# A gathered-expert transformer block on eight cores: transposing the gathered rows by DMA on SyncE's queue, and laying the weights out by ring slot

### What does this kernel compute?

```python
xn = layernorm(x)                                   # x: 2048 x 1024 per core
c_q, c_kv = xn @ W_DQ + b, xn @ W_DKV + b           # width 32
q, k, v = up-projections of c_q and c_kv, 8 heads of 128 (+32 shared key columns)
attn = softmax(q @ k.T / sqrt(160)) @ v @ W_O + b_O

gates = sinkhorn(xn @ router_w.T / temp, 3 iterations)
topk_gates, topk_idx = top 2 of gates, normalized
g, p = relu(xn @ wg[e]), xn @ wp[e]                 # wg, wp: 8 x 1024 x 2048
out[e] = (g * p) @ wo[e]                            # wo: 8 x 2048 x 1024
y = x + attn + sum over the two experts of gate * out[e]
```

### What does the change do?

The five tiles of an expert's gathered rows are transposed by `dma_start_transpose` from `xsb` straight into `xT`, on SyncE's queue, after the last `up_rest` of the expert before (`t_r`) and the gathers (`xs0` to `xs4`). TensorE waits for `xta` (first two tiles) and `xtb` (the other three) in front of each expert; ScalarE waits for `xta` before it writes `rs`; the next gathers wait for both. The DMA puts column 128c + p of a row on partition p of block c, so all the tensors that pair with it (the first-stage transposes, the router's and the small weights, the up weights) take this order. The up and down weights come from the host as `wup` and `wdn`, one ring slot after the other, so that a partition of a slot is one run of 16 KB in place of four runs of 4 KB. Left out below: the names of semaphores, the plan of PSUM slots, the fallback path for overfull experts, which is not run on these inputs, and three slices `c:D:8` that become `c * 128:(c + 1) * 128`.

```diff
--- before.py
+++ after.py
...
@@ -367,16 +358,33 @@
                 store_y(i)
-            for e, b in YBLOCK.items():
-
-                q.wait_ge(m["sc"], 80 * e)
-                for k in range(4):
-                    i = 4 * b + k
-                    q.dma_start(out=yg[k], in_=dy[i * 128:(i + 1) * 128, :]).then_inc(m["al%d" % k], 16)
-                for k in range(4):
-                    i = 4 * b + k
-                    q.wait_ge(m["v_y"], i + 1)
-                    q.dma_start(out=dy[i * 128:(i + 1) * 128, :], in_=yg[k]).then_inc(m["as"], 16)
+            def transpose_rows(e):
+                for j in range(5):
+                    r = 128 if j < 4 else 32
+                    if e == 0:
+                        q.wait_ge(m["xs%d" % j], 16)
+                    elif j == 0:
+                        q.wait_ge(m["t_r"], 2 * e)
+                        for k in range(5):
+                            q.wait_ge(m["xs%d" % k], 16 * (e + 1))
+                    q.dma_start_transpose(S["xT"][:, :, j * 128:j * 128 + r], xsb[0:r, j, 0:D]
+                                          ).then_inc(m["xta" if j < 2 else "xtb"], 16)
+            q.wait_ge(m["v_ls"], 1)
+            transpose_rows(0)
+            for e in range(E):
+                if e in YBLOCK:
+                    q.wait_ge(m["sc"], 80 * e)
+                    for k in range(4):
+                        i = 4 * YBLOCK[e] + k
+                        q.dma_start(out=yg[k], in_=dy[i * 128:(i + 1) * 128, :]).then_inc(m["al%d" % k], 16)
+                    for k in range(4):
+                        i = 4 * YBLOCK[e] + k
+                        q.wait_ge(m["v_y"], i + 1)
+                        q.dma_start(out=dy[i * 128:(i + 1) * 128, :], in_=yg[k]).then_inc(m["as"], 16)
+                if e + 1 < E:
+                    transpose_rows(e + 1)
             for k in range(NT // 2):
@@ -425,12 +433,10 @@
 
-                    hf, gp, ch = i // 4, (i % 4) // 2, i % 2
+                    hf = i // 4
                     if e >= 1:
                         g.wait_ge(m["t_r"], 2 * (e - 1) + hf + 1)
-                    src = dw["wp" if gp else "wg"][e, :, hf * 1024:(hf + 1) * 1024]
-                    g.dma_start(out=dst.rearrange("p (c f) -> p c f", c=4),
-                                in_=src.rearrange("(p c) f -> p c f", c=8)[:, 4 * ch:4 * ch + 4, :]).then_inc(m["w%d" % i], 16)
+                    g.dma_start(out=dst, in_=dw["wup"][e, i]).then_inc(m["w%d" % i], 16)
                 else:
@@ -438,20 +444,19 @@
                             g.wait_ge(m["t_o"], 5 * e)
-                    src = dw["wexp"][e, k * 512:(k + 1) * 512, :]
-                    g.dma_start(out=dst.rearrange("p (f d) -> p f d", f=4),
-                                in_=src.rearrange("(f p) d -> p f d", p=128)).then_inc(m["w%d" % i], 16)
+                    g.dma_start(out=dst, in_=dw["wdn"][e, k]).then_inc(m["w%d" % i], 16)
 
                 if j == 0 and e >= 1:
-                    g.wait_ge(m["t_x"], 5 * e)
+                    g.wait_ge(m["xta"], 32 * e)
+                    g.wait_ge(m["xtb"], 48 * e)
                     g.wait_ge(m["v_wl"], 2 * e)
                 g.indirect_dma_start(out=xsb[0:r, j, :].bitcast(I32), out_offset=None, in_=dxn, in_offset=off
-                                     ).then_inc(m["xs"], 16)
+                                     ).then_inc(m["xs%d" % j], 16)
 
...
@@ -825,15 +829,6 @@
 
-            def x_tile(e, j):
-                k = take(("X", e, j))
-                if j == 0:
-                    t.wait_ge(m["xs"], 5 * 16 * (e + 1))
-                r = 128 if j < 4 else 32
-                for c in range(8):
-                    mm = t.transpose(bankb(2 * k)[:, c * 128:c * 128 + r], xsb[0:r, j, c:D:8], S["eyeb"][0:r, 0:r])
-                mm.then_inc(m["t_x"], 1)
-
             def up(e, ft, i, nm, sem):
@@ -899,12 +894,11 @@
 
-            for j in range(5):
-                x_tile(0, j)
             for e in range(E):
                 kts = key_tiles(e)
-                t.wait_ge(m["v_x"], 5 * (e + 1))
+                t.wait_ge(m["xta"], 32 * (e + 1))
+                t.wait_ge(m["xtb"], 48 * (e + 1))
                 for ft in range(16):
@@ -930,10 +924,7 @@
                         q_proj(next_unit(e))
-                    if e + 1 < E:
-                        for j in XAT[q]:
-                            x_tile(e + 1, j)
-                    elif q == 0:
+                    if q == 0 and e + 1 == E:
                         range_flag()
@@ -1353,13 +1344,6 @@
 
-            def evac_rows(e, j):
-                k = WHERE[("X", e, j)]
-                r = 128 if j < 4 else 32
-                v.wait_ge(m["t_x"], 5 * e + j + 1)
-                v.tensor_copy(S["xT"][:, :, j * 128:j * 128 + r], bankb(2 * k).rearrange("p (c t) -> p c t", c=8)[:, :, 0:r]
-                              ).then_inc(m["v_x"], 1)
-
             def range_sums():
@@ -1378,6 +1362,8 @@
             def slot_weights(e):
+                for j in range(5):
+                    v.wait_ge(m["xs%d" % j], 16 * (e + 1))
                 v.tensor_copy(S["wl"][:, e % 2, 0:4].unsqueeze(2), xsw[:, 0:4, e:e + 1]).then_inc(m["v_wl"], 1)
@@ -1423,12 +1407,9 @@
                         evac_q(next_unit(e), WHERE[("Q", next_unit(e))])
-                    if e + 1 < E:
-                        for j in XAT[q]:
-                            evac_rows(e + 1, j)
-                            if j == 0:
-                                slot_weights(e + 1)
-                    elif q == 0:
+                    if q == 0 and e + 1 < E:
+                        slot_weights(e + 1)
+                    if q == 0 and e + 1 == E:
                         set_flag()
@@ -1603,7 +1584,7 @@
                 if e + 1 < E:
-                    s.wait_ge(m["t_x"], 5 * (e + 1) + 2)
+                    s.wait_ge(m["xta"], 32 * (e + 2))
                     s.wait_ge(m["v_wl"], 2 * (e + 2))
@@ -1642,19 +1623,25 @@
         "wo_attn": "L0_attn_W_O", "bo": "L0_attn_b_O",
-        "wg": "L0_ffn_wg", "wp": "L0_ffn_wp", "wexp": "L0_ffn_wo",
     }
 
+    up = np.empty((E, 2, 2, 2, 128, 4, 1024), f32)
+    for gp, nm in enumerate(("wg", "wp")):
+        w = arr("L0_ffn_" + nm).reshape(E, 2, 4, 128, 2, 1024)
+        up[:, :, gp] = w.transpose(0, 4, 1, 3, 2, 5)
+    mm["wup"] = up.reshape(E, 8, 128, 4096)
+    mm["wdn"] = np.ascontiguousarray(arr("L0_ffn_wo").reshape(E, 4, 4, 128, D).transpose(0, 1, 3, 2, 4)).reshape(E, 4, 128, 4096)
     eye, ones = np.eye(128, dtype=f32), np.ones((128, 128), f32)
     for k, nm in enumerate(("W_DKV", "W_KR", "W_DQ")):
-        pk[:, KW + 256 * k:KW + 256 * (k + 1)] = arr("L0_attn_" + nm).reshape(128, 256)
+        pk[:, KW + 256 * k:KW + 256 * (k + 1)] = arr("L0_attn_" + nm).reshape(8, 128, 32).transpose(1, 0, 2).reshape(128, 256)
         pk[32 * k:32 * (k + 1), KB] = arr("L0_attn_b_" + nm[2:])
...
```

More of the change, by code:

```diff
@@ L40 @@
 XRING = 3
-SEM_NAMES = (["qc", "qk", "qwo", "qc2", "xw", "xs", "wt", "sc", "as"]
+SEM_NAMES = (["qc", "qk", "qwo", "qc2", "xw", "wt", "sc", "as"]
              + ["x%d" % i for i in range(16)] + ["ys%d" % i for i in range(8)]
+             + ["xs%d" % i for i in range(5)] + ["xta", "xtb"]
              + ["al%d" % i for i in range(4)] + ["yg%d" % i for i in range(5)]
              + ["w%d" % i for i in range(NW)]
-             + ["t_pre", "t_tr", "t_pj", "t_tm", "t_q", "t_s", "t_pv", "t_uz", "t_gt", "t_wp",
-                "t_x", "t_r", "t_hr", "s_rr", "v_rr", "v_hr", "t_g", "t_p", "t_o", "t_wf", "t_y",
+             + ["t_pre", "t_tr", "t_pj", "t_tm", "t_q", "t_s", "t_pv", "t_gt", "t_wp",
+                "t_r", "t_hr", "s_rr", "v_rr", "v_hr", "t_g", "t_p", "t_o", "t_wf", "t_y",
                 "v_pre", "v_st", "v_nm", "v_tr", "v_tm", "v_q", "v_uz", "v_rz", "v_un", "v_ac", "t_z", "v_g", "v_t",
-                "v_h", "v_x", "v_ea", "v_y", "v_wt",  "v_zf", "v_wc", "v_rt", "v_ob", "v_ls", "p_mv", "p_wm", "v_tk", "s_tr", "v_fl", "v_fl2", "t_zf",
+                "v_h", "v_ea", "v_y", "v_wt",  "v_zf", "v_wc", "v_rt", "v_ob", "v_ls", "p_mv", "p_wm", "v_tk", "s_tr", "v_fl", "v_fl2", "t_zf",
                 "s_sd", "s_xn", "s_pj", "s_ex", "s_g", "s_relu", "s_uz", "v_er", "v_wl", "s_rs", "p_r"]
@@ L98 @@
 JORD = (0, 4, 1, 2, 3)
-XAT = ((0, 1), (), (2, 3), (4,), ())
 GFT = ((1, 2, 3, 4, 5), (10, 11, 12, 13, 14))
@@ L150, in plan @@
             use(("Q", 1), (0, 1, 2))
-    for j in range(5):
-        use(("X", 0, j), (0, 1, 2))
     for e in range(E):
@@ L179, in plan @@
                 use(("Q", next_unit(e)), (0, 1, 2))
-            if e + 1 < E:
-                for j in XAT[q]:
-                    use(("X", e + 1, j), [k for k in ((0, 1, 2, 3) if q >= 2 else (0, 1, 2)) if k != where[("O", e, q)]])
     return where, before
@@ L209, in freed @@
         return "v_y", i + 1
-    if k == "X":
-        return "v_x", 5 * i + use[2] + 1
     if k == "R":
@@ L234, in build_nc @@
     dw = {}
```

(21 more changed lines are left out.)

### Where does the old version spend its time?

How to read it: one execution, slowest core, us unless ns; L and a number is a source line. 1 busy time by engine, 2 the same in 40 slices (tenths; PEclk the granted TensorE clock), 3 DMA queues, 4 the chain that set the end, 5 groups by cost and what they waited for, 6 DMA issues and landing times.

```text
span 1032.0 us, 16983 instructions; the slowest of 8 cores (1022.5 to 1032.0 us)
## 1 busy us (share of the span) xinstructions
PE 969.5 (94%) x5915; PEld 407.2 (39%) x5915; DVE 591.9 (57%) x766; ACT 382.3 (37%) x472; POOL 244.5 (24%) x245
## 2 busy tenths in 40 slices
PE   5677799999996899999999999999999999999996
PEld 2332243444332343344334433344334433344442
DVE  5955556355662646655766656664765566562331
ACT  3758745103551044521544045503453055301110
POOL 4420520223221141213122141123031222211101
PEclk8989799999998899999999999999999999999998
DMA  9989599799999969997999979896999899798921
GB/s 260 343 165 231 90 163 163 183 151 156 202 186 193 176 164 219 174 198 181 194 229 195 191 145 196 160 159 165 218 193 194 184 156 198 136 192 166 228 63 66
DMA packets 79163, 186.40 MB, mean 181 GB/s; under 512 B 7615, under 2 KB 7871, under 8 KB 79039
## 3 DMA queue, kind: packets, MB, share of 16 engines
q0 software_dynamic: 65056, 146.72, 79.3%
q1 hardware_dynamic: 11952, 38.44, 10.8%
q10 hardware_dynamic: 2064, 0.07, 0.1%
HBM read 250.44 MB, written 38.86 MB: 280 GB/s over the span
## 4 chain that ended last, share of the span: by engine, by line
PE 88%; DVE 5%; issue 2%; ACT 1%; another core or an unknown queue 1%; DMA 1%; SPq 0%; DVEq 0%; ACTq 0%; POOL 0%; POOLq 0%
PE psum L844 44%; PE psum L877 22%; PE psum L710 6%; PE psum L727 4%; PE psum L854 3%; PE psum L834 2%; PE psum L892 2%; DVE s_bst L1056 2%; PE psum L746 2%; DMA s_ring<-x 1%; ACT s_Eb L1548 1%; PE psum L736 1%; PE psum L629 1%; PE psum L592 1%
## 5 line engine op out<-in xcount | busy, mean ns | idle before, releaser
L844 PE MATMUL psum<-s_xT,s_ring 128*128 128x512 bf16 x2048 | 461.5, 380 | 0.9 <-DVE s_xT L1360 0.9
L1548 ACT ACTIVATE s_Eb<-psum 128x1024 bf16<-128x1024 f32 x256 | 247.8, 1025 | 164.1 <-PE psum L712 164.0
L844 PEld LDWEIGHTS psum<-s_xT,s_ring 128*128 128x128 bf16 x2048 | 191.6, 98 | 245.1 <-issue 28.4
L1267 DVE TENSOR_TENSOR s_zac<-s_zac,s_Eb 128x1024 f32<-128x1024 f32 x198 | 233.9, 1222 | 88.3 <-ACT s_Eb L1548 88.2
L877 PE MATMUL psum<-s_ring,s_moe 128*128 128x512 bf16 x1024 | 228.2, 380 | 0.0
L1594 ACT ACTIVATE s_rl<-psum 128x512 bf16<-128x512 f32 x128 | 76.5, 597 | 305.8 <-PE psum L844 305.1
L1409 DVE TENSOR_TENSOR s_moe<-s_rl,psum 128x512 bf16<-128x512 bf16 x128 | 88.1, 688 | 133.6 <-PE psum L844 131.2
L877 PEld LDWEIGHTS psum<-s_ring,s_moe 128*128 128x128 bf16 x1024 | 97.8, 98 | 119.9 <-issue 7.7
L1277 DVE SCALAR_TENSOR_TENSOR s_yg<-psum,s_wl,s_yg 128x1024 f32<-128x1024 f32 x32 | 41.0, 1282 | 108.2 <-PE psum L877 92.6
L710 PE MATMUL psum<-s_qt,s_P 64*128 64x512 bf16 x256 | 80.7, 387 | 1.9 <-DVE s_qt L1234 1.4
L476 POOL DMA_INDIRECT y<-s_yg,s_lsts x32 | 31.6, 988 | 210.3 <-DVE s_yg L1277 179.9
(11 more groups left out here) (188 smaller groups left out, 618.2 us busy)
## 6 DMA issues: line engine op xcount, KB each, us to landing
s_ring<-wg POOLq DMA_DIRECT2D x32, 1024.0 KB, 19.4
s_ring<-wp POOLq DMA_DIRECT2D x32, 1024.0 KB, 28.9
s_ring<-wexp POOLq DMA_DIRECT2D x32, 1024.0 KB, 24.9
s_ring<-x SPq DMA_DIRECT2D x16, 512.0 KB, 16.4
y<-s_ring SPq DMA_DIRECT2D x16, 512.0 KB, 21.7
s_yg<-y SPq DMA_DIRECT2D x16, 512.0 KB, 14.3
y<-s_yg SPq DMA_DIRECT2D x16, 512.0 KB, 9.4
xn_rows<-s_moe SPq DMA_DIRECT2D x16, 256.0 KB, 11.2
```

The source lines that it names most:

```text
L844: mm = t.matmul(bank(2 * k + i), wt[:, c % 4, (ft % 8) * 128:(ft % 8 + 1) * 128], S["xT"][:, c, 0:TC], start=(c == 0), stop=(c == 7))
L1267: v.tensor_tensor(S["zac"][:, p, :], S["zac"][:, p, :], S["Eb"][:, n2 % 4, :], ALU.add).then_inc(m["v_ac"], 1)
L1548: s.activation(out=S["Eb"][:, n2 % 4, :], in_=slot(WHERE[("S", n2)]), func=AF.Exp, scale=SC).then_inc(m["s_ex"], 1)
```

### How long did it take before?

| | before |
|---|---|
| time, median of 3 runs | 1033.5 us (1033.39 to 1043.31) |
| the profiled execution's own time | 1033.6 us |
| its span on the slowest core (the eight: 1022.5 to 1032.0) | 1032.0 us |
| TensorE / VectorE / ScalarE / GpSimd busy | 94% / 57% / 37% / 24% |
| mean granted TensorE clock, share of full | 0.977 |
| software DMA queue (weights, gathers, scatters): packets, MB, share of 16 engines | 65056, 146.72, 79.3% |
| hardware DMA queue of SyncE | 11952, 38.44, 10.8% |
| share of the chain that ended last: PE | 88% |
| PE on that chain by line: 844 (up), 877 (down), 834 (transposes of gathered rows) | 44%, 22%, 2% |

### What did the forecast say?

TensorE was taken to bound the kernel around the expert stage. 1033.5 - 22 (transposes) + 3 (expert 0) + 2 (now and then a late landing) = 1016.5, say 1016 us, range 1004 to 1052.

### Faster or slower?

Run time went up by 26.0%.

| | before | after |
|---|---|---|
| time, median | 1035.3 us (4 runs) | 1308.9 us (4 runs, 1303.2 to 1326.6) |
| ratio after / before | | 1.2605, 95% interval 1.2511 to 1.2700 |
| the profiled execution's own time | 1033.6 us | 1308.5 us |
| its span on the slowest core (the eight) | 1032.0 us (1022.5 to 1032.0) | 1306.8 us (1236.4 to 1306.8) |
| TensorE busy / share of the span | 969.5 us / 94% | 965.7 us / 74% |

What follows compares the result with a forecast made beforehand.

Steps and rivals of the forecast that it cites:

- What TensorE is rid of: TensorE at experts 1 to 7: 280 of the 320 transposes, standing between down matmuls, go; 22 us of 25.2 us gained.
- how long the transposes take: SyncE's queue, per expert: five pipelined DMA transposes, 1.1 MB, take 20 to 30 us if not much slower than plain transfers.
- the other side: Transposes in small pieces between weight-load pieces take 45 us, not 30: about 1110 us; at 35 us near 1045; slower, chance 0.34.
- the price of being late: In front of each of seven experts: at 45 us for the transposes TensorE stands 14 us, 98 us against 22 saved.
- the deadline at the next expert's start: All five transposes must land between 208.3 us and the next expert's start at 239.5 us: 31 us, just met.
- the earlier deadline: First two transposes, 0.5 MB, before ScalarE's leftover copy, whose PSUM slot the fourth down group takes: about 15 us, just met.
- Expert 0: In front of expert 0: about 4 us of transposes and copies go, 7 us of landing come, 3 us lost.
- The long runs: Weight loads in 16 KB runs: should get lighter, but TensorE does not wait for them; alone given nothing.

### Why was the prediction wrong?

It forecast 1016 us (1004 to 1052), faster with a chance of 0.52; the kernel took 1308.9.

**The main cause.** The transposes cut each expert's rows into 4512 packets of some 256 bytes, and beside the weight loads that GpSimd sends at the same moment only one of those passes for one packet of the weight queue: 239 and 239 packets in 10 us, a turn 0.67 us long, 20 times slower than the 1871 packets in 4 us that pass when the weights are done. ScalarE may copy the leftover output only when the first two transposes have landed, since the copy overwrites their source. It waited 46 us on average (319.8 / 7), and TensorE, whose third full down group needs the PSUM slot that the copy frees, stood 211.8 us in seven experts, and 60.7 us in front of the first for the transposes themselves. With the weight loads held until the transposes had landed, five of them took 8.3 us, and the kernel 1068.8 us.

**What TensorE is rid of.** The forecast took 22 us off TensorE for the transposes of experts 1 to 7, of 25.2 us in all. They went, but TensorE's busy time fell by only 3.8 us: all other work together took 21.4 us more (965.7 against 944.3), as the clock fell to 0.50 of full speed, the 1.2 GHz level, while TensorE stood (155 to 188 us), to a mean of 0.68 over the stretch of a later wait, and was still at 0.88 in the down groups behind it, where it had been 1.00; a down matmul took 396 ns on average, not 380. The gain was spent on matmuls at the lower of the two clock levels.

**The step that failed: how long the transposes take.** The prediction took the landing times of plain transfers on the same queue, 14.3 us for 512 KB and 11.2 for 256 KB, and drew 20 to 30 us for 1.1 MB; beside the weight loads the first two alone took 51.3 us in the first of the waits (265.0 to 316.2), and all five about 55. Plain transfers on that queue have packets of some 3 KB on average (38.44 MB in 11952); the transposes have packets of 256 bytes. What counted beside the full queue was the number of packets, not of bytes. The stores behind the 11.2 us were also no measure of a full queue: they were sent from 20 to 61 us, where the weight queue was busy for about a third (33.9% from 30 to 75 us). The prediction did name small pieces between the pieces of the weight loads as the way to the other side, at 45 us and about 1110 us, and so had the right mechanism as the less likely one and too small. The Trainium skill states it on the page "DMA: Bandwidth & Descriptors", section "Queues, rings and completion order": each engine goes round robin between its queues, a packet at a time. The traces agree, with all but equal counts from both queues in three kernels (239 and 239; 770 and 766; 228 and 224), though not in every stretch, as told under what stays open.

**The second step: the price of being late.** The forecast of 45 us in place of 30 was priced at 14 us per expert, by the deadline at the next expert's start. But the earlier deadline, which the prediction had found (the first two transposes about 15 us after the leftover rows, because ScalarE's copy holds a PSUM slot), is what bound: 211.8 / 7 = 30 us per expert. While it stood, TensorE could not do the down groups meant to cover the transposes. Yet with the copy put elsewhere and that wait taken away the kernel took 1584.1 us (one run), since the down groups then free ring slots, more down weights are loaded (four loads more in the first such wait), and the transposes passed packet for packet with them for over 80 us.

**Expert 0.** The forecast had 3 us lost in front of it; it waited 60.7 us, beside eight weight loads and 2 MB of output weights. The same cause: from 140 to 160 us 1064 packets passed on the weight queue and 1065 on the transposes'.

**The long runs.** The weights as runs of 16 KB in place of 4 KB were given nothing in the forecast. Alone they cost 1.5% (1047.2 against 1030.7 us): the y tiles landed in 25.0 us in place of 14.3, and TensorE's score matmuls waited for the adds to them. Together with the transposes they cost far more: the transposes alone took 1108.9 us, with the long runs 1308.9, because they make each turn three times as long (0.21 to 0.67 us). Of the 273.6 us lost, 78 come with the transposes alone and 17 with the runs alone; the other 179 appear only with both.

**What was right.** TensorE bounds the kernel at the experts, both deadlines came to bind (the earlier one here, the later one with the copy put elsewhere), and the chain before has the transposes on it. Even so no run had the 22 us: with 4 KB runs and the loads held until the transposes had landed, where TensorE waits 0.6 us for them, the kernel took 1.0127 (1.0079 to 1.0174) of the time before, and the kernel before with its loads held 1.0154 (1.0132 to 1.0176). The average core did gain about 7 us by the DMA transposes in that comparison (1031.0 against 1025.6 us, and 1041.0 against 1028.4). Holding the weight loads cost more than that: in the kernel before 11 us of waits for late weights, with the DMA transposes 6 us of those and 28 us of waits for adds to rows of y, where there had been 12.

**What stays open.** The turns do not account for every microsecond. They are clean in the first of the seven waits and in some 10 to 25 us of each of the others. In two of those both queues crept for 15 to 20 us after the first transposes were sent, as in this stretch from 412 to 430 us:

```profile
DMA packets 219, 0.43 MB, mean 24 GB/s; under 512 B 172, under 2 KB 172, under 8 KB 172
...
q0 software_dynamic: 50, 0.39, 69.6%
q1 hardware_dynamic: 169, 0.04, 44.4%
```

Fifty weight packets and 169 transpose packets in 18 us, at 24 GB/s, a weight packet taking 4.0 us. ScalarE's longest wait, 56.2 us, has this stretch in it. And in six of the seven waits the transposes were slow once more for 5 to 10 us near the end, when the weight queue was mostly idle, as from 742 to 746 us:

```profile
q1 hardware_dynamic: 211, 0.05, 122.5%
q0 software_dynamic: 36, 0.18, 17.0%
```

That is 211 transpose packets in 4 us, where 1871 had passed in the first wait. Why either happens was not tried. With the loads held and 16 KB runs, TensorE no longer waits for the transposes at all, so both come with weight loads sent beside them; that they are turns is not shown.

### What carries over to other kernels?

Before a transfer is moved onto a DMA queue, count its packets and ask which other queue is full at that moment. Here it got about one packet for each of the other's, so an estimate of its landing time is its packets per engine times the length of the other queue's packet, or the time in which that queue empties, if that is shorter; some waits here were longer still. Long runs gave the weight queue about a tenth more bytes per busy time, and made the y tiles on the other queue land in 25.0 us in place of 14.3; as nothing had waited for the weights, the kernel lost by them. An early wait that looks misplaced may be what holds back the traffic that does the harm, so look at what it lets go before it is taken away.

### What did the runs show of the hardware?

- Two full queues passed packets about one for one, at two sizes of the larger packet: 239 and 239 in 10 us with weight packets of 8 KB (written, from 16 KB read), 770 and 766 with 2 KB. In some stretches of the changed kernel they did not (50 and 169 in 18 us).
- Five transposes of SBUF rows (1.1 MB) with all but empty queues beside them land 8.3 us after the first is sent, 0.24 us for each of 34 blocks of 128 x 128. The Trainium skill's page "VectorE: DVE Perf Modes", section "The three transpose paths", gives 1309 ns for one such block by DMA; a single transfer here took 2.4 us at least, so in a pipeline the measured rate is over five times that page's, and it is the one to plan with.
- Packets of the weight queue take 0.65 us on average with 16 KB runs and 0.20 us with 4 KB runs (96.5% of 16 x 10 us over 770). In those stretches the queue moved 1.70 MB and 1.53 MB in 10 us, at the same busy share: the long ones move about a tenth more, and still the kernel with them alone is slower.
